# Reordering the second softmax, one extension copy, one low part and the first z tile's scale in an eight-core token, attention and quantised feed-forward kernel

**Trace summary.** How to read it: one execution, slowest core, us unless ns; L and a number is a source line. 1 busy time by engine, 2 the same in 40 slices (tenths; PEclk the granted TensorE clock), 3 DMA queues, 4 the chain that set the end, 5 groups by cost and what they waited for, 6 DMA issues and landing times.

```text
span 89.7 us, 1364 instructions; the slowest of 8 cores (87.1 to 89.7 us)
## 1 busy us (share of the span) xinstructions
PE 80.4 (90%) x471; PEld 66.5 (74%) x471; DVE 60.9 (68%) x117; ACT 45.6 (51%) x99; POOL 51.4 (57%) x79
## 2 busy tenths in 40 slices
PE   5989686999969989999999999999999999998800
PEld 5977475987848868887799979889999866864500
DVE  0115446298658779897999399778547737889760
ACT  4056207876698928666182102431269448558300
POOL 5557405964898978879600800079853702686850
PEclk9999999999999999999999999999999999999998
DMA  0888184989994000000000000000000000030045
GB/s 0 246 239 247 35 259 90 292 208 385 359 335 146 7 0 4 0 4 4 7 0 0 0 0 0 0 7 0 0 0 0 0 0 0 0 117 0 0 161 190
DMA packets 4246, 7.50 MB, mean 84 GB/s; under 512 B 960, under 2 KB 2000, under 8 KB 4240
## 3 DMA queue, kind: packets, MB, share of 16 engines
q1 hardware_dynamic: 3792, 6.76, 23.8%
q0 software_dynamic: 160, 0.27, 1.7%
q10 hardware_dynamic: 288, 0.39, 1.5%
HBM read 6.37 MB, written 1.05 MB: 83 GB/s over the span
## 4 chain that ended last, share of the span: by engine, by line
PE 56%; DMA 19%; POOL 8%; ACT 6%; issue 3%; DVE 2%; SPq 1%; DVEq 0%; POOLq 0%
PE acc L711 13%; PE acc L834 13%; DMA raw_vo<-in_wvo 10%; PE acc L811 6%; PE tr L860 6%; DMA xs<-in_emb,idx 5%; POOL wvo_lo L374 4%; DMA idx<-in_x_idx 4%; POOL xs L343 3%; PE tok L860 3%; PE acc L936 3%; PE acc L889 3%; PE acc L881 3%; PE acc L882 3%; ACT wvo_hi L490 2%
## 5 line engine op out<-in xcount | busy, mean ns | idle before, releaser
L490 ACT ACTIVATE wqk_hi<-acc 128x512 fp32r<-128x512 f32 x8 | 4.8, 598 | 13.2 <-PE acc L834 6.8
L374 POOL TENSOR_TENSOR wvo_lo<-raw_vo,wvo_hi 128x512 fp32r<-128x512 f32 x6 | 8.7, 1461 | 2.8 <-ACT wvo_hi L490 2.8
L711 PE MATMUL acc<-zt_hi,qk_hi 128*128 128x256 f32 x32 | 9.2, 286 | 0.0
L711 PE MATMUL acc<-zt_hi,qk_lo 128*128 128x256 f32 x32 | 9.0, 281 | 0.0
L711 PE MATMUL acc<-zt_lo,qk_hi 128*128 128x256 f32 x32 | 9.0, 281 | 0.0
L414 POOL TENSOR_SCALAR raw_qk<-raw_qk 128x512 f32<-128x512 f32 x4 | 3.2, 796 | 7.1 <-issue 7.1
L562 ACT ACTIVATE zt<-tok,bet,gam 128x128 f32<-128x128 f32 x16 | 6.0, 459 | 2.4 <-PE tok L823 2.4
L1003 DVE TENSOR_TENSOR wqk_lo<-acc,wqk_hi 128x512 fp32r<-128x512 f32 x8 | 5.3, 671 | 1.9 <-ACT wqk_hi L490 1.9
L834 PE MATMUL acc<-vo_hi,zt_hi 128*128 128x512 f32 x16 | 6.4, 399 | 0.0
L834 PE MATMUL acc<-vo_lo,zt_hi 128*128 128x512 f32 x16 | 6.3, 396 | 0.0
L834 PE MATMUL acc<-vo_hi,zt_lo 128*128 128x512 f32 x16 | 6.3, 396 | 0.0
(11 more groups left out here) (193 smaller groups left out, 253.8 us busy)
## 6 DMA issues: line engine op xcount, KB each, us to landing
raw_vo<-in_wvo SPq DMA_DIRECT2D x4, 512.0 KB, 9.6
raw_qk<-in_wqk SPq DMA_DIRECT2D x3, 512.0 KB, 4.7
raw_qk<-in_ffn_w SPq DMA_DIRECT2D x1, 1024.0 KB, 8.8
out<-raw_vo SPq DMA_DIRECT2D x3, 256.0 KB, 2.1
raw_qk<-in_wqk ACTq DMA_DIRECT2D x1, 256.0 KB
raw_qk<-in_wqk SPq DMA_DIRECT2D x1, 256.0 KB, 4.4
pos_sb<-in_pos SPq DMA_DIRECT2D x1, 256.0 KB
fb_bc<-in_ffn_b SPq DMA_DIRECT2D x1, 256.0 KB, 9.0
```

Of the source, the lines that this page charges most:

```text
L374: pool.tensor_tensor(wvo_lo[:, c, a, :], raw_vo[:, c, a, :], wvo_hi[:, c, a, :].bitcast(F32), ALU.subtract).then_inc(wvo_lo_ready, 1)
L490: return act.activation(dst, src, ACT.Copy, **kw)
L711: ins = pe.matmul(out_ap, l, r, start=(n == 0), stop=(n == len(terms) - 1))
```

**Starting point.**

- median of 3 runs: 92.14 us (92.0 to 92.31)
- the profiled execution: 91.6 us, span 89.7 us on its slowest core
- spans of the eight cores: 87.6, 88.8, 89.2, 87.1, 88.0, 88.8, 89.7, 87.8 us
- granted TensorE clock, mean of the cores: 0.985 to 1.000
- TensorE matmuls busy: 80.4 us (90%)
- VectorE busy: 60.9 us (68%)
- GpSimd busy: 51.4 us (57%)
- ScalarE busy: 45.6 us (51%)

**Reference program.**

```python
def reference(x, emb_table, conv_w, conv_b, spos0, spos1, qkv, o_proj, gamma, beta, ffn_w, ffn_b):
    # token stage, per sequence of 512 ids, E = 128 channels
    e  = emb_table[x] * sqrt(128) + positional_encoding(512, 128)      # [512, 128]
    xt = transpose(e)                                                  # [128, 512]
    xc = causal_conv1d(xt, conv_w, taps=3) + conv_b                    # [128, 512]
    def softpos(m, spos):
        sel = softmax(m, axis=channels)
        return concatenate([m, einsum('jt,jk->kt', sel, spos)])
    h = concatenate([softpos(xt, spos0), softpos(xc, spos1)])          # [512, 512]
    # attention on the layer-normed h, with a second layer norm inside
    a  = layernorm(h)
    xn = layernorm(a) * gamma + beta
    q, k, v = xn @ qkv[:, 0:512], xn @ qkv[:, 512:1024], xn @ qkv[:, 1024:]
    h = h + a + softmax(causal(q @ k.T / sqrt(512))) @ v @ o_proj
    # feed-forward with weights and rows quantised to 8 bits
    return h + quantised_linear(layernorm(h), ffn_w, ffn_b)
```

**Patch.** On ScalarE the exponentials of the second softmax go ahead of the rounding of the second v/o chunk, and the copy of the first extension out of PSUM moves from ScalarE to VectorE. On VectorE the maxima of the convolution rows go ahead of the low part of the first sel, the low part of o of the second chunk is made there and no longer on GpSimd, and `normalise(0)` goes ahead of the first two low parts of qk. On GpSimd the scale of the first z tile is computed ahead of the low parts of v of chunks 1 to 3, and the rest of its constants stays behind them. TensorE's waits are adapted to this; its order is the same.

```diff
--- before.py
+++ after.py
@@ -374,6 +374,16 @@
                 pool.tensor_tensor(wvo_lo[:, c, a, :], raw_vo[:, c, a, :], wvo_hi[:, c, a, :].bitcast(F32),
                                    ALU.subtract).then_inc(wvo_lo_ready, 1)
 
+            def z_scale(g):
+
+                rows = LN_GROUPS[g]
+                n = g * LN_STEPS
+                lone_wait(pool, h_moments, rows.stop)
+                pool.tensor_scalar(vz[:, rows], mv_h[:, rows, 1], 1.0 + EPS, EPS * EPS, ALU.mult, ALU.add)\
+                    .then_inc(ln_step, 1)
+                pool.wait_ge(ln_step, n + 1)
+                pool.tensor_tensor(scale_z[:, rows], vz[:, rows], minus_half[:, rows], ALU.pow).then_inc(ln_step, 1)
+
             def ln_constants(g):
 
 
@@ -384,10 +394,8 @@
                 rows = LN_GROUPS[g]
                 n = g * LN_STEPS
                 m, v = mv_h[:, rows, 0], mv_h[:, rows, 1]
-                lone_wait(pool, h_moments, rows.stop)
-                pool.tensor_scalar(vz[:, rows], v, 1.0 + EPS, EPS * EPS, ALU.mult, ALU.add).then_inc(ln_step, 1)
-                pool.wait_ge(ln_step, n + 1)
-                pool.tensor_tensor(scale_z[:, rows], vz[:, rows], minus_half[:, rows], ALU.pow).then_inc(ln_step, 1)
+                if g:
+                    z_scale(g)
                 pool.tensor_scalar(ve[:, rows], v, 1.0, EPS, ALU.mult, ALU.add).then_inc(ln_step, 1)
                 pool.wait_ge(ln_step, n + 3)
                 pool.tensor_tensor(r1[:, rows], ve[:, rows], minus_half[:, rows], ALU.pow).then_inc(ln_step, 1)
@@ -456,7 +464,7 @@
             tok_h()
             wvo_lo_part(0, 1)
             wvo_lo_part(0, 0)
-            wvo_lo_part(1, 1)
+            z_scale(0)
             wvo_lo_part(1, 0)
             wvo_lo_part(2, 0)
             wvo_lo_part(3, 0)
@@ -538,9 +546,9 @@
                 act.activation(h[:, 2, :], conv_bank[:, :], ACT.Identity, bias=conv_bias[:, 0:1])\
                    .then_inc(h_ready[2], 1)
 
-            def tok_ext(n):
-                act.wait_ge(ext_ps, n + 1)
-                copy(h[:, 2 * n + 1, :], tok[1 - n][:, :]).then_inc(h_ready[2 * n + 1], 1)
+            def tok_ext():
+                act.wait_ge(ext_ps, 2)
+                copy(h[:, 3, :], tok[0][:, :]).then_inc(h_ready[3], 1)
 
             def qk_hi_part(n):
                 j = QK_ORDER[n]
@@ -650,15 +658,14 @@
             tok_conv()
             weight_hi(raw_vo, wvo_hi, 0, vo_loaded, wvo_hi_ready)
             tok_sel(0)
+            tok_exp_rows(1, tok[0][:, :].rearrange("p (j e) -> p j e", j=NT))
             weight_hi(raw_vo, wvo_hi, 1, vo_loaded, wvo_hi_ready)
-            tok_exp_rows(1, tok[0][:, :].rearrange("p (j e) -> p j e", j=NT))
-            tok_ext(0)
             weight_hi(raw_vo, wvo_hi, 2, vo_loaded, wvo_hi_ready)
             tok_sel(1)
             weight_hi(raw_vo, wvo_hi, 3, vo_loaded, wvo_hi_ready)
             for n in range(NT):
                 qk_hi_part(n)
-            tok_ext(1)
+            tok_ext()
             zt_full(0)
             vo_hi_part(0)
             vo_hi_part(1)
@@ -803,9 +810,9 @@
                 for k, (n, j) in enumerate(order):
                     l, r = ((wvo_hi, wvo_hi), (wvo_hi, wvo_lo), (wvo_lo, wvo_hi))[n]
                     if pair == 0 and n == 1:
-                        pe.wait_ge(wvo_lo_ready if c < 2 else wo_lo_ready, 2 * c + 1 if c < 2 else c - 1)
+                        pe.wait_ge(wo_lo_ready if c else wvo_lo_ready, max(c, 1))
                     if pair == 0 and n == 2:
-                        pe.wait_ge(wvo_lo_ready, 2 * c + 2 if c < 2 else c + 3)
+                        pe.wait_ge(wvo_lo_ready, c + 2)
                     if pair == 1 and c == 0 and n == 0:
                         pe.wait_ge(qk_lo_ready, QK_ORDER.index(j) + 1)
                     ins = pe.matmul(vo_bank[j][:, :], l[:, c, 0, cols(j)], r[:, c, 1, :],
@@ -1051,6 +1058,10 @@
                 dve.tensor_reduce(nmx[:, 1, :], tok[0][:, :].rearrange("p (j e) -> p j e", j=NT), AX_X, ALU.max,
                                   negate=True).then_inc(tok_max, 1)
 
+            def tok_ext():
+                dve.wait_ge(ext_ps, 1)
+                dve.tensor_copy(h[:, 1, :], tok[1][:, :]).then_inc(h_ready[1], 1)
+
             def tok_softmax(n):
                 dve.wait_ge(tok_exp, n + 1)
                 dve.reciprocal(ersum[:, n, :], esum[:, n, :]).then_inc(tok_rec, 1)
@@ -1257,19 +1268,21 @@
             wqk_lo_part(3)
             h_statistics(1, 0)
             h_means(1, 0)
+            tok_conv_max()
             tok_sel_lo(0)
-            tok_conv_max()
             h_statistics(2, 2)
+            tok_ext()
             tok_softmax(1)
+            wo_lo_part(1)
             h_statistics(3, 1)
             wo_lo_part(2)
             tok_sel_lo(1)
             h_means(3, 1)
             h_means(3, 2)
             wo_lo_part(3)
+            normalise(0)
             qk_lo_part(0)
             qk_lo_part(1)
-            normalise(0)
             qk_lo_part(2)
             h_statistics(4, 3)
             h_means(4, 3)
```

**Effect.** Change in run time: -0.7%.

The kernel after took 91.31 us in the median (90.8 to 92.79), the kernel before on the same chip 92.31 us. The ratio is 0.993, with a 95% interval of 0.9903 to 0.9958: faster by 0.7%. All ratios and mean spans here are of the fast executions of both kernels, while the medians count the few slow ones too. The profiled execution took 90.99 us.

What follows compares the result with a forecast made beforehand. TensorE was taken to bound the kernel where the change acts, so only its waits count: 0.74 + 0.23 - 0.15, about 0.8 us gained. Forecast 91.3 us, range 90.9 to 92.0.

Steps and rivals of the forecast that it cites:

- The wait for the second softmax goes: Second softmax's transposes, at 26.65 on the slowest core: TensorE's 0.74 us idle goes, as exponentials no longer follow the 1.06 us rounding.
- The normalised rows: Second softmax: rows ready by 25.7, about when TensorE wants them, despite VectorE's extension copy costing perhaps 0.7 us.
- a matter of single cores: Another core nearly setting the end waits 0.5 us, not 0.74, so part may be lost in the maximum over cores.
- The wait for the first z tile goes: First z tile's transposes: TensorE's 0.23 us wait goes, as GpSimd loses one of six low parts and z is ready.
- A new wait of 0.1 to 0.2 us ahead of the first extension: Extension's matmul, at 22.97 before: sel's low part follows the maxima, ends near 23.1, so TensorE waits 0.1 to 0.2 us.
- TensorE is dense behind the second softmax: Where the change acts, TensorE's matmuls follow each other; VectorE's added low part got no price in the sum.
- strongest danger: VectorE delivers sel's second low part or z tiles 1, 2 late; TensorE stalls over 1 us, 92.5 us; slower: 0.09.
- Behind 33 us nothing changes: Behind 33 us: order unchanged and TensorE dense, so the gain should last.

Runs made afterwards that it cites:

- first half alone: Kernel before with second exponentials ahead of second v/o rounding, maxima ahead of first sel low part, first extension copied by VectorE; ratio to before 1.0027 (0.9981 to 1.0072).
- second half alone: Kernel before with second chunk's o low part on VectorE, first z tile's scale and normalisation early; ratio to before 0.9966 (0.993 to 1.0001).

**Why the prediction was right, and where its steps missed.**

The forecast was 91.3 us, 0.8 us less than before, and the kernel took 91.31 us in the median; against before on the same chip it was 0.7% faster (ratio 0.993, interval 0.9903 to 0.9958), which is 0.65 us. The forecast added two waits that go (0.74 and 0.23 us), took off 0.15 us for a new one, and put everything behind them at nothing. Of these steps two held and three were missed, and that the time came out is in part luck. On the slowest core of before the whole of the work took 65.79 us; a core of the kernel after whose second v/o chunk landed as late (2.28 us behind the first q/k product of the last chunk, against 2.39 us) took 64.73 us, 1.06 us less, while the best core gained nothing. Both waits were larger than forecast and two more terms went the good way; the loss of 0.45 us that was put at nothing went the other way. That the slowest of eight cores then came down by 0.65 us, near the 0.8 us forecast, follows from none of the single terms.

**The wait for the second softmax goes (0.74 us, or 0.5 us on another core): held.** On every core the way from the first v/o product to the second sel's transposes now takes 1.36 to 1.39 us, where the two cores with a late second v/o chunk took 2.08 and 2.29 us. This isn't luck with the loads: on three cores of the kernel after (0, 3 and 6) the chunk lands 1.97 to 2.53 us behind the first q/k product of the last chunk, as on those two (2.18 and 2.39 us). The normalised rows, forecast for 25.7, were ready at 25.57 on core 6, with the copy of the extension (0.69 us, forecast 0.7 us) ahead of them. The forecast also said rightly that this is a matter of single cores. But it took the wait as the main gain, and the times don't bear that out: with the exponentials alone put back behind the rounding the kernel still took 0.9937 of before (0.9889 to 0.9985), and the one late core of that trace lost 0.27 us there and won 0.35 us in the stretch behind.

**The wait for the first z tile goes (0.23 us): held, and larger.** The stretch before those transposes shrank by 0.37 us on the median, as TensorE's real gap is larger than the idle time that its row gives: on the slowest core of before the last matmul ahead of them started at 31.73 and they at 32.35, 0.62 us apart, where the matmuls before them follow every 0.23 us. With the first z tile's scale and normalisation alone put back in their old places 0.23 us of it returned.

**A new wait of 0.1 to 0.2 us ahead of the first extension, as the row maxima go ahead of the low part of sel: missed.** Seven of eight cores show none (2.16 to 2.19 us from the q/k product to the extension, against 2.17 us before). The forecast let the low part of sel end near 23.1, 2.3 us behind that product. On core 0 of the kernel after it ends at 22.38, 2.05 us behind it and 0.13 us ahead of the extension, as the maxima take up 0.25 us in which VectorE had stood idle ahead of the low part. Core 6 has 0.29 us; there the first v/o chunk landed late, 0.12 us behind the q/k product, and its rounding stands ahead of that of sel.

**TensorE is dense behind the second softmax: missed by 0.45 us.** This is the step that failed. The forecast gave VectorE's copy about 0.7 us, the time of such a pass alone, and its added low part no price in the sum. It named the loss only as its strongest danger: TensorE would stall for over 1 us there and the time be 92.5 us. The danger was real, and its size was 0.45 us. Core 0 of the kernel after shows what VectorE's passes took (timeline of VectorE, and the two rows of TensorE that follow the first and the second low part):

```profile
24.86 1.34 DVE L1010 TENSOR_TENSOR wvo_lo<-raw_vo,wvo_hi 128x512 fp32r<-128x512 f32 x1
...
26.13 0.68 DVE L1085 BATCH_NORM_STATS2 st_h<-h 128x6 f32<-128x512 f32 x1
...
26.26 0.73 PE L818 MATMUL tr<-wvo_lo,wvo_hi 128*128 128x512 f32 x2
...
26.73 1.18 DVE L1010 TENSOR_TENSOR wvo_lo<-raw_vo,wvo_hi 128x512 fp32r<-128x512 f32 x1
...
27.83 0.68 DVE L1010 TENSOR_TENSOR sel_lo<-tok,sel_hi 128x512 fp32r<-128x512 f32 x1
...
27.96 0.73 PE L818 MATMUL tr<-wvo_lo,wvo_hi 128*128 128x512 f32 x2
...
28.59 1.02 DVE L1010 TENSOR_TENSOR wvo_lo<-raw_vo,wvo_hi 128x512 fp32r<-128x512 f32 x1
```

The three o low parts took 1.34, 1.18 and 1.02 us. The first ends at 26.20 and the second at 27.91, and the matmuls that read them start at 26.26 and 27.96. By the starts TensorE loses 0.16 us at the first and 0.33 us at the second, and elsewhere in this stretch nothing that the kernel before doesn't lose too: that is the whole of the 0.5 us on this core (3.69 us against 3.19 us). GpSimd on the same core makes its low parts in these rows:

```profile
24.35 1.31 POOL L374 TENSOR_TENSOR wvo_lo<-raw_vo,wvo_hi 128x512 fp32r<-128x512 f32 x1
...
25.61 1.75 POOL L374 TENSOR_TENSOR wvo_lo<-raw_vo,wvo_hi 128x512 fp32r<-128x512 f32 x1
```

VectorE's pass starts at 24.86 in the middle of GpSimd's, and 24.35 + 1.31 + 0.69 is 26.35, about where it ends (26.20); GpSimd's next one, 1.75 us, then takes half a microsecond more. When VectorE was first, as on core 0 of the kernel before, it took its 0.69 us and GpSimd paid:

```profile
24.87 0.69 DVE L1003 TENSOR_TENSOR wvo_lo<-raw_vo,wvo_hi 128x512 fp32r<-128x512 f32 x1
...
24.92 1.81 POOL L374 TENSOR_TENSOR wvo_lo<-raw_vo,wvo_hi 128x512 fp32r<-128x512 f32 x1 [0.24 <-ACT wvo_hi L490]
```

So one waits for the other for about the rest of the instruction. With GpSimd held back until VectorE's low part was made, that part took 0.68 us on all cores. The Trainium skill says this on its page "SBUF — State Buffer", section "Who interferes with whom": a VectorE instruction with two inputs in SBUF contends with a GpSimd instruction that reads SBUF, one with at most one such input (outside its modes that use two ports) does not, and who starts first decides who blocks. By that rule, the trace agrees: the statistics (one SBUF input) and the low part of sel (one input from PSUM) kept their 0.68 us. As a result the way from the second sel's transposes to the second extension grew from 3.24 to 3.70 us on the median core. Moving the statistics behind the second of these low parts didn't help (3.88 us), nor did holding GpSimd back until VectorE's first one was made (3.95 us): TensorE then waited for GpSimd's low parts instead, its matmuls starting at 27.84 and 29.55 on core 0, 0.06 us behind their ends. Giving that first low part back to GpSimd made the stretch 4.05 us.

**Behind 33 us nothing changes: missed by 0.2 us, to the good.** From the first v tile to the end of VectorE's last addition the work took 47.36 us before and 47.14 us after, on the median. Core 6 of the kernel before:

```profile
49.68 1.96 POOL L409 PARTITION_ALL_REDUCE ws_bc<-ex  x1 [5.54 <-issue]
...
53.80 0.63 DVE L1003 TENSOR_TENSOR wqk_lo<-acc,wqk_hi 128x512 fp32r<-128x512 f32 x1
...
54.29 0.27 PE L860 MATMUL tok<-zt_hi,wqk_lo 128*128 128x128 f32 x1
...
54.48 0.33 PE L860 MATMUL tok<-zt_hi,wqk_hi 128*128 128x128 f32 x1
```

and of the kernel after:

```profile
49.01 1.95 POOL L417 PARTITION_ALL_REDUCE ws_bc<-ex  x1 [5.66 <-issue]
...
53.13 0.63 DVE L1010 TENSOR_TENSOR wqk_lo<-acc,wqk_hi 128x512 fp32r<-128x512 f32 x1
```

GpSimd's reduction of the quantisation weights started 10.44 us after the first v tile (39.24) before and 10.13 us (38.88) after. VectorE's reciprocals and the low part of q (53.80) follow it, and in the kernel before TensorE's score products have a gap there, 54.29 to 54.48 and 54.48 to 54.65 where they else come every 0.11 us. Counted from the first v tile, TensorE's starts fall behind those of the kernel after by 0.15 us at these two and by 0.03 us at 60.14, and nowhere else by as much on this core: that is nearly all of its 0.2 us. Why the reduction itself starts earlier isn't shown. With only the first z tile or only the low part put back the tail stayed at 47.16 us, so either is enough for it; with the exponentials, the maxima and the extension copy alone it was 47.45 us.

**The main cause.** What makes the kernel faster is the second half of the change, the low part of o on VectorE with the early scale and normalisation of the first z tile; without it the exponentials' new place gains nothing. The exponentials, the maxima and the extension copy alone took 1.0027 of before (0.9981 to 1.0072), an interval that doesn't meet that of the whole change (0.9903 to 0.9958): the second v/o chunk is rounded later, four low parts (5.94 us in a row) wait for it, TensorE stands 0.6 us for them and 0.3 us for z, and every core needs 18.4 us or more from the last q/k chunk to the first v tile, as much as the slowest core of before. The low part on VectorE and the early z alone took 0.9966 (0.993 to 1.0001, which just holds 1), with a median core 0.47 us faster than before (17.21 against 17.68 us); with the exponentials alone put back it was 0.9937 (0.9889 to 0.9985). Of the two parts of this half the low part counts for more in the times: put back on GpSimd it left 0.9973 (0.9934 to 1.0012), while with z alone put back it stayed at 0.9929 (0.9879 to 0.9979). These intervals overlap, so that isn't shown.

What the first half adds is seen on cores whose second v/o chunk lands late. The way from the first q/k product of the last chunk to the first v tile, in us, by when that chunk landed (in brackets the landing behind that product):

| kernel | landed before it | landed late |
|---|---|---|
| before | 17.44 to 17.46 | 18.22 (2.18), 18.44 (2.39) |
| first half alone | 18.42 | 18.42 (2.05), 18.42 (2.09) |
| second half alone | 17.20 to 17.21 | 18.13 (2.30) |
| both | 17.58 | 17.58 (2.28), 17.67 (1.97) |

On an early core the second half alone is best; on a late one both are needed, and in the profile before the two late ones had the longest spans (89.7 and 89.2 us), which is what the time counts. Each cell is of one to three cores of one execution, and the 18.13 us hold 0.15 us for a first chunk that came late as well. Where that first chunk lands behind the product, the change gains nothing on this way: 18.11 us before (0.04), 18.27 us after (0.12). For the two late cores of before the work became 0.72 us (core 2) and 1.06 us (core 6) shorter, if the late core of after stands for them, and the time fell by 0.65 us.

**What stays open.** Whether the first half adds anything to the second in the time: 0.993 (0.9903 to 0.9958) and 0.9966 (0.993 to 1.0001) overlap, and so do the kernel with the exponentials alone put back (0.9937) and the kernel after. The traces alone speak for it, and a trace holds few late cores.

**What to carry to other kernels.**

Where the time is that of the slowest of several cores, read the stretch on every core before a wait is priced: here the best core gained nothing and the late ones 0.7 to 1.1 us. Before a pass with two operands in SBUF is moved to VectorE's queue, look at what GpSimd does at that moment, and take the duration from a row in which both are busy (1.34 us and not 0.69 us). And a step that is moved ahead makes those behind it late: ask which queue feeds on the one that was displaced, here GpSimd's low parts on a rounding.

**What the runs showed of the hardware.**

A subtraction of two SBUF operands of 128x512 in 32 bits took VectorE 0.65 to 0.69 us alone and 0.74 to 1.84 us when it started while GpSimd did the same operation; GpSimd took 1.27 to 1.32 us alone and up to 1.83 us when VectorE was first. Passes of VectorE that read one operand from SBUF, or one from PSUM and one from SBUF, took 0.67 to 0.69 us in the same stretches. The two reorderings tried against the collision didn't win it (3.88 and 3.95 us against 3.70 us). It was absent where VectorE's pass fell into the time in which GpSimd waited for its next rounding: with the second half alone, on core 0, the two took 0.69 and 1.29 us, one behind the other.
